# One-hot marks of the last stage: ten comparisons a block on the Pool engine in place of one on VectorE

### Which function is being tuned?

```python
edge_index = jnp.stack([src, dst])
# layer 0: messages go from node src to node dst (sorted)
ea = edge_attr @ W_edge.T + b_edge
aggr = segment_sum(relu(x[src] + ea), dst, num_segments=N_NODES)
h = relu(((1.0 + eps) * x + aggr) @ W1.T + b1)
x = layernorm(x + h @ W2.T + b2)
# layer 1: the same edges the other way round, from dst to src (not sorted)
dst, src = edge_index[0], edge_index[1]
x = layernorm(x + segment_sum(edge_weight[:, None] * x[src], dst, num_segments=N_NODES))
```

### What was edited?

`key_marks` moves from VectorE to Pool. There it is ten `tensor_scalar` instructions a block, each of which compares the fixed row 0 to 63 with one number per partition, read from the 97th word of a message, and writes 64 columns. It waits for the same loads and for the same buffers to come free, and TensorE waits for the last of the ten.

```diff
+            def key_marks(i, s, k, q):
+
+                tiles, rows = size(i, s)
+                pool.wait_ge(s_sorted[q], 16 * (k + 1))
+                if had(i, s, 2):
+                    pool.wait_ge(n1.sum_mm, 2 * i + s - 1)
+                pool.sem_inc(s_pool_go, 1)
+                for c in range(2 * tiles):
+                    ins = nc.gpsimd.tensor_scalar(F.key_hot[0:CAP, s, c * HALF:(c + 1) * HALF], count_key[0:CAP, :],
+                                                  F.sorted[0:CAP, q, c * WORDS + D:(c + 1) * WORDS], None, ALU.is_equal)
+                ins.then_inc(n1.key_hot, 1)
+
...
                 steps(pool, (0, place))
+                steps_of_four(pool, (2, key_marks))
...
-            def key_marks(i, s, k, q):
-
-                tiles, rows = size(i, s)
-                dve.wait_ge(s_sorted[q], 16 * (k + 1))
-                if had(i, s, 2):
-                    dve.wait_ge(n1.sum_mm, 2 * i + s - 1)
-                dve.sem_inc(s_dve_go, 1)
-                n = 2 * tiles
-                nc.vector.tensor_tensor(
-                    F.key_hot[0:CAP, s, 0:n * HALF].rearrange("p (k h) -> p k h", h=HALF),
-                    F.sorted[0:CAP, q, 0:n * WORDS].rearrange("p (k w) -> p k w", w=WORDS)[:, :, D:WORDS].to_broadcast([CAP, n, HALF]),
-                    count_key[0:CAP, :].unsqueeze(1).to_broadcast([CAP, n, HALF]), ALU.is_equal).then_inc(n1.key_hot, 1)
-
...
-                steps_of_four(dve, (2, key_marks), (1, lambda i, s, k, q: add_h(i, s)),
+                steps_of_four(dve, (1, lambda i, s, k, q: add_h(i, s)),
                               (0, lambda i, s, k, q: invert_root(n1, i, s)), (1, lambda i, s, k, q: statistics1(i, s)),
```

### What does the profiler show before the change?

The page is one execution under the profiler, slowest core; times in us unless marked ns, Lnnn a source line. Parts: engine busy times, 40 slices in busy tenths (PEclk is TensorE's granted clock), DMA queues, the critical chain, the costliest instruction groups (busy, mean ns, idle before and its releaser), DMA issues.

```text
span 1514.7 us, 40418 instructions
## 1 busy us (share of the span) xinstructions
PE 1168.1 (77%) x8582; PEld 1017.2 (67%) x8583; DVE 1141.5 (75%) x4674; ACT 803.0 (53%) x1914; POOL 793.0 (52%) x797
## 2 busy tenths in 40 slices
PE   0638887988798788888988989899999974666654
PEld 0318787888787777767777877777777773555543
DVE  8617787888778788867677677777777746999996
ACT  0314454445444444356666566666666623777776
POOL 1027777777767666407777677776666761000000
PEclk9968788687879999969999789999999985555555
DMA  0056666666656565334444344444444316888885
GB/s 19 17 85 172 171 165 163 167 169 171 154 153 154 149 161 152 101 114 130 126 131 140 103 139 127 133 135 129 126 124 124 108 52 171 225 218 220 223 221 140
DMA packets 258029, 215.09 MB, mean 142 GB/s; under 512 B 186424, under 2 KB 236403, under 8 KB 257981
## 3 DMA queue, kind: packets, MB, share of 16 engines
q1 hardware_dynamic: 152793, 121.68, 31.0%
q10 hardware_dynamic: 80164, 54.17, 12.4%
q0 software_dynamic: 25024, 38.65, 10.7%
HBM read 121.34 MB, written 73.87 MB: 129 GB/s over the span
## 4 chain that ended last, share of the span: by engine, by line
PE 39%; DVE 20%; issue 16%; ACT 10%; DMA 6%; DVEq 4%; ACTq 3%; POOL 2%; SPq 1%; POOLq 0%
PE mid L1482 13%; PE tot_ps L1459 7%; PE tot_ps L1555 5%; DMA sorted_dram<-work,put_col 4%; PE mid L1436 4%; PE wide L1459 4%; DVE stats L1291 4%; DVE nodes L1372 3%; ACT attr_t L839 2%; ACT work L808 2%; DVE work L1193 2%; PE wide L1425 2%; DVE mv L1301 2%; ACT work L822 2%; ACT work L819 2%
## 5 line engine op out<-in xcount | busy, mean ns | idle before, releaser
L736 POOL DMA_INDIRECT sorted_dram<-work,put_col x391 | 405.4, 1037 | 222.3 <-issue 167.1
L709 POOL DMA_INDIRECT work<-in_x,get_col x391 | 381.2, 975 | 206.0 <-issue 109.1
L1482 PE MATMUL mid<-nodes,work 128*128 x1918 | 262.0, 300 | 27.2 <-issue 19.5
L1482 PEld LDWEIGHTS mid<-nodes,work 128*128 128x128 f32 x1918 | 249.1, 213 | 38.8 <-issue 38.6
L1459 PE MATMUL tot_ps<-work 128*128 128x96 f32 x1154 | 194.9, 315 | 85.5 <-ACT work L822 80.0
L1459 PEld LDWEIGHTS tot_ps<-work 128*128 128x128 f32 x1154 | 171.6, 224 | 100.1 <-DVE nodes L1178 90.5
L1523 PE MATMUL mid<-work 112*64 112x96 f32 x1564 | 146.2, 373 | 106.7 <-DVE work L1364 106.7
L856 ACT ACTIVATE nodes<-nodes,shift,rstd (+1 forms) x391 | 148.6, 455 | 130.2 <-DVE shift L1316 130.2
L1523 PEld LDWEIGHTS mid<-work 112*64 112x64 f32 x1564 | 123.3, 225 | 129.6 <-DVE work L1364 68.1
L856 ACT ACTIVATE work<-nodes,shift,rstd 128x96 f32 (+1 forms) x391 | 148.7, 455 | 34.7 <-issue 34.1
L1159 DVE TENSOR_SCALAR work<-count_up,local_col 128x512 f32<-128x512 f32 x313 | 154.7, 495 | 0.0
(11 more groups left out here) (145 smaller groups left out, 1671.7 us busy)
## 6 DMA issues: line engine op xcount, KB each, us to landing
sorted_dram<-zeros ACTq DMA_DIRECT2D x79, 424.4 KB
work<-sorted_dram SPq DMA_DIRECT2D x78, 424.4 KB, 3.8
work<-rows_dram SPq DMA_DIRECT2D x156, 160.0 KB
work<-in_edge_attr SPq DMA_DIRECT2D x78, 240.0 KB
work<-in_x SPq DMA_DIRECT2D x78, 240.0 KB
nodes<-work SPq DMA_DIRECT2D x78, 240.0 KB
out_h<-work ACTq DMA_DIRECT2D x78, 240.0 KB, 4.3
work<-in_x,get_col POOLq DMA_INDIRECT x391
```

Of the source, the lines that this page charges most:

```text
L709: nc.gpsimd.indirect_dma_start(to[0:rows, s, g * D:(g + 1) * D], None, rows_of, bass.IndirectOffsetOnAxis(ap=get_col[0:rows, s, g:g + 1], ...
L736: nc.gpsimd.indirect_dma_start(sorted_dram, bass.IndirectOffsetOnAxis(ap=put_col[0:rows, s, g:g + 1], axis=0), F.msg1[0:rows, s, g * WORDS ...
L1482: ins = nc.tensor.matmul(mid[s][0:rows, g * D:(g + 1) * D], F.hot1[:, s, at:at + rows], nodes[:, bass.ds(first[g] * D + j * D, D)], start= ...
```

### How fast was the old version?

| what | value |
|---|---|
| median of 3 runs | 1519.61 us (1512.49 to 1522.6) |
| profiled execution | 1516.58 us, span 1514.7 us |
| busy over the whole span | PE 77%, DVE 75%, ACT 53%, POOL 52% |
| granted TensorE clock, mean | 0.812 of full speed |
| last stage | from about 1260 us to the end |

### What was predicted before the run?

VectorE was taken to bound the last stage at 3.08 us a block; relieved, the DMA engines would hold it at about 2.75 us, Pool just under. 0.33 x 78 = 26 us less, a few lost: 1519.6 to 1496 us, range 1480 to 1552.

### What happened to the run time?

Change in run time: +6.0%.

| | before | after |
|---|---|---|
| median of 4 runs, us | 1521.11 (1512.49 to 1525.5) | 1611.94 (1603.23 to 1615.03) |
| profiled execution, us (span) | 1516.58 (1514.7) | 1611.27 (1609.2) |
| busy of VectorE over the span | 1141.5 us | 1089.5 us |
| busy of Pool over the span | 793.0 us | 1114.8 us |

The ratio is 1.0595 (95% interval 1.0532 to 1.0658): the change costs 6%, where 1.6% less was forecast.

A forecast was written before the change was run, and what follows sets the result against it.

The forecast's parts named there:

- VectorE bounds the last stage: Last stage, 79 blocks: VectorE was said to set the pace, busy 92.25 of 100 us, 3.08 us between additions.
- the comparison takes 0.82 us of its path in every block: Last stage, VectorE: the comparison that goes away was said to take 0.82 us of the 3.08 us a block.
- 2.26 us a block would be left: Last stage, VectorE: need per block without the comparison, 3.08 - 0.82 = about 2.26 us.
- ScalarE and the DMA engines come next: Last stage: with VectorE relieved, ScalarE at 2.42 us and the DMA engines at 2.65 us a block come close.
- a block would take about 2.75 us: Last stage: block time after the change, down from 3.08 us, 0.33 x 78 = 26 us less.
- The DMA engines' "least" of 2.65 us: Last stage: DMA engines' least time per block, 0.86 x 3.08 = 2.65 us, estimated at 2.75 in practice.
- ScalarE, put at 2.42 us a block: Last stage: ScalarE, where nothing holds it back, starts a new block of normalising every 2.42 us.
- the price of a comparison on Pool: Last stage, Pool: 228 ns for each 64-column comparison, from selects at 0.83 ns a column and 175 ns fixed.
- the forecast 2.3: Last stage, Pool: ten comparisons of a block take 2.3 us, perhaps 2.5 us with waits.
- this way to lose: Last stage: at 350 ns a comparison Pool sets the pace, 3.5 us a block, 39 us more, 1559 us.
- slower by over 1%: Whole kernel: the outcome of a time over 1% longer than before, given a chance of 0.29.

### Why was the prediction wrong?

The main cause of the 6% is the price of a `tensor_scalar` on Pool, paid ten times a block. Each of the 782 comparisons took 416 ns from one to the next, 4.16 us for the ten of a block, while the whole block had taken 3.05 us before. Pool was busy for 100.00 of 100 us and every other engine waited for it, so that it set the pace: 4.13 us a block, 1.08 us more, 84 us over 78 blocks.

The price was tested at three widths: ten of 32 columns took 333 ns each, ten of 64 columns 416, five of 128 columns 577. That is one line: 254 ns fixed and 2.53 ns a column. So of the 4.16 us of a block 2.54 are ten times the fixed cost and 1.62 are the 640 columns. It stays as it is if the operation is a subtraction (417 ns) and doesn't fall if the number is a constant (431 ns), and it was the same at the start of the stage, while all the other compute engines were idle (the first ten comparisons took 4.2 us). The granted TensorE clock was 0.50 of full speed in this stage before and after, so the clock has no part in the loss.

The engine isn't the whole of it: with the same ten instructions on VectorE they followed each other after 160 ns, but in VectorE's own chain, so that a block took 3.95 us and the kernel 1597.8 us, 14 less than with the ten on Pool. One comparison of 640 columns on Pool was not run; an estimate from the line, beyond the widths tested (254 + 640 x 2.53 ns), is 1.87 us a block, less than the 2.59 us that the other engines need.

Point by point:

- The prediction said that VectorE bounds the last stage (busy for 92.25 of 100 us), that the comparison takes 0.82 us of its path in every block, and that 2.26 us a block would be left. That was right, but for the overlap with the next instruction: the addition behind the comparison began 0.75 us after it. Relieved of it, VectorE was busy for only 52.20 of 100 us, some 2.2 us of each block of 4.13.
- That ScalarE and the DMA engines come next, and that a block would take about 2.75 us, was right in kind and a little too high. With only three of the ten comparisons made (the other seven left out) a block took 2.59 us, the DMA engines were busy for 0.94 of the time, and the whole took 1489.4 us, 2.0% less than before. The room was there. But two of its terms missed. The DMA engines' "least" of 2.65 us was their busy share times the block's time, and that product fell to 2.5 us a block in this run and to 2.4 (0.58 of 4.13) after the change: a busy share is not a fixed amount of work. And ScalarE, put at 2.42 us a block, took 2.64 in this run, with no wait for another engine.
- The step that failed was the price of a comparison on Pool. It was taken from what the trace had that was nearest, two selects (`affine_select`): 282 ns for 128 columns and 708 ns for 640, so 0.83 ns a column and 175 ns fixed, 228 ns for 64 columns. Both terms were too small, the fixed one by 79 ns (254 in place of 175) and the one per column by a factor of three (162 ns for 64 columns in place of 53). Ten times the 188 ns that were missing are the 1.9 us between the forecast 2.3 and the measured 4.16.
- The Trainium skill bears on this term: "GPSIMD Engine Reference", section "Elementwise — side-by-side cycle accounting", gives Pool about 2.6 cycles an element for an elementwise `tensor_tensor` of two tensor inputs, and the page's "Specifications" put it at 1.2 GHz; an estimate from that page is 2.2 ns a column. It is close to the 2.5 ns measured here, and three times the 0.83 ns of the selects. The same page's "Engine selection" calls operations with one input roughly line-rate; taken as one element a cycle that is an estimate of 0.83 ns. These comparisons have one tensor input and one number per partition, and the measurement decides: 2.5 ns.
- The prediction had named this way to lose: a comparison that costs 350 ns instead of a select's 228 would make the kernel take 1559 us. The mechanism was this one; the size, 416 ns, was larger still, and with it the same sum gives (4.16 - 3.05) x 78 = 87 us more. The price was wrong by a factor of 1.8. The range, 1480 to 1552 us, didn't even hold the 1559 us of the way to lose, though slower by over 1% had a chance of 0.29.
- Of the 94.5 us between the two profiled spans 84 are the longer blocks, some 3 the first block's marks, and some 7 arose ahead of the last stage, where the change does nothing. With all comparisons on VectorE the stage began later still (its first load was issued at 1269.1 us, against 1265.5 after and 1258.6 before), and four runs of the kernel before differ by 13 us, so the 7 are put down to variation between executions. Why the stages ahead vary isn't shown.

What stays open: why a column of a `tensor_scalar` costs Pool three times what a column of a select does, and which part of the 254 ns is the engine taking up an instruction and which the start of its reads and writes. And with the constant in place of the number one comparison lasted less (367 ns) and yet the next came no sooner; what fills the gap of some 60 ns isn't shown.

### What carries over to other kernels?

Before work is moved to an idle engine, price it with that very instruction on that engine, at two widths: a different operation of the same engine is no stand-in, even if its name and shape are near. Where that price, times ten, comes within 20% of the time that the other engines need, it decides whether the change gains or loses. Count instructions as well as columns: one of 640 columns cut in ten cost 1.60 us instead of 0.75 even on VectorE, from its start to the start of the next instruction. And an idle engine has only as much room as one block takes; for ten comparisons of 64 columns within 2.59 us Pool would have to take 259 ns each, which is hardly more than the 254 ns of its fixed cost alone.

### What was not expected of the hardware?

- On Pool a `tensor_scalar` costs 2.5 ns a column, a select 0.83 ns, both with one tensor read and one written. The selects are single instructions, of 640 columns in bf16 and of 128 in f32, but a bf16 select of 128 columns took 282 ns too, so the type doesn't explain it; the `tensor_scalar` of 128 columns lasted 591 ns. The row of the kernel before:

```profile
L688 POOL TENSOR_SCALAR_AFFINE_SELECT before<-before 128x128 bf16<-128x128 bf16 x1 | 0.3, 282 | 0.0
```

- Pool's instructions overlap a little when the scalar comes from memory (443 ns from start to end, 416 from one to the next), and don't when it is a constant (367 and 431).
- No trace here shows Pool slowed by VectorE or the other way round: 416 ns with VectorE idle at the start of the stage and as a mean of the whole stage, and VectorE's addition took 651 ns before and 658 after. The Trainium skill, "GPSIMD Engine Reference", section "Key points", says that the two share interfaces to SBUF and contend when VectorE's instruction has two SBUF inputs or runs in a two-port mode; VectorE's addition here takes one input from PSUM and one from SBUF, so it is not one with two SBUF inputs, and the 651 and 658 ns agree with that.
